# Content scores eight slots behind the position scores instead of five, in a decoder layer's relative self-attention

**Profiler page.** How to read it: one execution, slowest core, us unless ns; L and a number is a source line. 1 busy time by engine, 2 the same in 40 slices (tenths; PEclk the granted TensorE clock), 3 DMA queues, 4 the chain that set the end, 5 groups by cost and what they waited for, 6 DMA issues and landing times. The chain is left out here.

```text
span 2763.8 us, 57100 instructions
## 1 busy us (share of the span) xinstructions
PE 2233.4 (81%) x20980; PEld 1808.0 (65%) x20980; DVE 1872.8 (68%) x3583; ACT 1606.7 (58%) x2307; POOL 500.3 (18%) x820
## 2 busy tenths in 40 slices
PE   7878887888887878778788778887867799797994
PEld 3556666666676666656666666666645577597993
DVE  5547777776776776766667777776778677664564
ACT  3356676666666666666666666666633466543551
POOL 1011111111111111111111111111101200157034
PEclk9968899888889898897888998898788899878997
DMA  7789999999999999998999999999840300114454
GB/s 272 271 296 336 334 351 333 319 324 308 334 325 325 329 335 316 325 327 310 316 327 328 335 335 334 318 336 320 315 148 0 156 1 0 38 57 157 132 172 132
DMA packets 233838, 713.55 MB, mean 258 GB/s; under 512 B 34427, under 2 KB 71791, under 8 KB 232559
## 3 DMA queue, kind: packets, MB, share of 16 engines
q1 hardware_dynamic: 207471, 649.25, 66.1%
q0 software_dynamic: 26112, 60.87, 8.1%
HBM read 345.61 MB, written 364.38 MB: 257 GB/s over the span
## 5 line engine op out<-in xcount | busy, mean ns | idle before, releaser
L587 DVE CUSTOM_DVE_ANT_0 sc<-pa,bd 128x1024 f32<-128x1024 f32 x512 | 626.6, 1224 | 455.3 <-issue 364.7
L547 ACT ACTIVATE sc<-sc,mn 128x1024 f32<-128x1024 f32 x512 | 588.5, 1150 | 393.3 <-DVE mn L587 388.1
L580 DVE COPY pt<-pp 128x512 f32<-128x512 f32 x1024 | 666.6, 685 | 100.4 <-PE pp L511 96.0
L554 ACT ACTIVATE ub<-pu 128x1152 f32<-128x1152 f32 x512 | 575.4, 1124 | 236.3 <-PE pu L469 234.4
L511 PE MATMUL pp<-ident_sb,sc 128*128 128x128 f32 x4096 | 668.5, 316 | 0.2 <-ACT sc L547 0.2
L469 PE MATMUL pu<-rp,qv 48*128 48x384 f32 (+2 forms) x1920 | 469.7, 367 | 234.1 <-DVE mn L587 216.1
L511 PEld LDWEIGHTS pp<-ident_sb,sc 128*128 128x128 f32 x4096 | 527.2, 161 | 122.0 <-issue 121.5
L469 PEld LDWEIGHTS pu<-rp,qv 48*128 48x128 f32 x1920 | 324.9, 211 | 261.7 <-issue 240.2
L530 PE MATMUL po<-pt,vh 128*32 128x128 f32 x8192 | 375.9, 308 | 143.0 <-DVE pt L580 136.3
L473 PE MATMUL pa<-kk,qu 48*128 48x512 f32 x1024 | 418.6, 492 | 0.0
L530 PEld LDWEIGHTS po<-pt,vh 128*32 128x32 f32 x8192 | 215.1, 119 | 288.9 <-DVE pt L580 261.7
(11 more groups left out here) (209 smaller groups left out, 2695.5 us busy)
## 6 DMA issues: line engine op xcount, KB each, us to landing
ring<-ub SPq DMA_DIRECT2D x512, 576.0 KB, 4.7
bd<-ring SPq DMA_DIRECT2D x512, 512.0 KB, 6.1
qsplit<-parts SPq DMA_DIRECT2D x48, 512.0 KB, 4.1
qv<-qsplit POOLq DMA_DIRECT2D x192, 64.0 KB, 3.9
kk<-qsplit POOLq DMA_DIRECT2D x192, 64.0 KB, 4.1
qu<-qsplit POOLq DMA_DIRECT2D x192, 64.0 KB, 6.2
xsort<-zeros SPq DMA_DIRECT2D x16, 624.0 KB, 6.9
sorted_x<-xsort SPq DMA_DIRECT2D x78, 128.0 KB, 2.6
```

Source lines behind the costliest of these rows:

```text
L547: nc.scalar.activation(sc[:, g % 4, :], sc[:, g % 4, :], ACT.Exp, scale=-1.0, bias=mn[:, g % 4:g % 4 + 1]).then_inc(s_exp, 1)
L554: nc.scalar.activation(ub[:, g % 4, :].rearrange("p (c n) -> p c n", c=3), pu[:, :, 0:UB], ACT.Copy).then_inc(s_ub, 1)
L580: nc.vector.tensor_copy(pt[:, g % 2, c * 512:(c + 1) * 512], pp[:, c, :]).then_inc(s_pt, 1)
L587: nc.vector.tensor_tensor_reduce(out=sc[:, g % 4, :], in0=pa[:, :], in1=bd[:, g % 4, :], scale=1.0, scalar=3e38, op0=ALU.add, op1=ALU.min, ...
```

**Timings so far.**

| what | before |
|---|---|
| median of three runs | 2767.56 us (2751.26 to 2777.65) |
| the profiled execution | 2765.96 us, span 2763.8 us |
| mean granted TensorE clock | 0.869 of full |
| busy: TensorE, VectorE, ScalarE | 81%, 68%, 58% |
| all the core's traffic, mean | 258 GB/s; about 0.93 of the DMA engines' time from 100 to 2000 us |
| VectorE a tile in self-attention | total 1224 ns, two copies of 685 ns |
| ScalarE a tile | 1150 ns exponential, 1124 ns copy of `pu`, 273 ns of `po` |
| write of `ub`, read of `bd`, issue to landing (median) | 4.7 us, 6.1 us |
| reads of `bd` issued from 1000 to 1600 us | 162 |

**Reference program.**

```python
q = (w @ Wq.T)...; k = (w @ Wk.T)...; v = (w @ Wv.T)...     # B=4, L=1024, H=16 heads of 16
rp = (r @ Wr.T).reshape(2 * Lq - 1, H, d_head)...
AC = jnp.einsum('bhid,bhjd->bhij', q + u_bias[None, :, None, :], k)
BD = jnp.einsum('bhid,hjd->bhij', q + v_bias[None, :, None, :], rp)
BD = _rel_shift(BD)
attn = jax.nn.softmax((AC + BD) * scale, axis=-1)
out = jnp.einsum('bhij,bhjd->bhid', attn, v)
```

**Modification.** One constant: in slot s the content scores, the total and the exponential work on tiles three slots older than before. `TURN` and the number of slots follow it. The write and the read of the ring keep their distance of three steps in the sync engine's order, all buffers keep their number, and every wait keeps its form.

```diff
@@ -388,7 +388,7 @@
         ring = d["ring"]
 
         NG = NH * TPB
-        LAG = 5
+        LAG = 8
         READ = 3
         TURN = LAG + 2
         SLOTS = NG + TURN + 2
```

**Predicted.** The prediction took DMA throughput, coupled too tightly to the ring read's latency, as the bound; about 90 us back less some 6 us of filling, net 80 to 85 us, gave 2685 us, 8 in 10 between 2630 and 2765.

**After the run.** The edit saved 9.4% of the run time.

The changed kernel takes 2504.5 us (median of 4 runs, 2501.96 to 2505.97) beside 2762.5 us for the kernel before in the same comparison: a ratio of 0.906, with a 95% interval of 0.902 to 0.911. The profiled execution took 2504.54 us, span 2502.7 us, at a mean granted TensorE clock of 0.921.

What follows compares the result with a forecast made beforehand.

Steps and rivals of the forecast that it cites:

- The mechanism: Self-attention's ring read: time from issue to need grows from 5.8 to 13.5 us against a 6.1 us landing, so latency leaves the path.
- The ceiling: Self-attention: DMA throughput stays; at share 0.98 to 0.99 the slot is about 3.52 us, 512 slots giving back about 90 us.
- its own row: Profile row cited for self-attention's full-clock stretches: DMA share 1.00 at 356 GB/s, TensorE busy 6.5 of 10 us.
- the same sum: Whole kernel: about 90 us back over 512 slots, some 6 us more filling, net 80 to 85 us less.
- the stretches at full clock: Parts of self-attention where DMA engines were called full; where the clock falls to 0.69, DMA falls to 0.77 and 272 GB/s.
- strongest way to a slower time: Self-attention: TensorE gets less clock, and writes queued behind held reads restore the waiting: 2800 us; slower by over 1%, 0.07.
- VectorE's 2.59 us: VectorE's work per tile in self-attention, claimed to lie under the forecast slot of about 3.52 us.
- the three slots more of filling: Filling of the pipeline with the longer lag: three more slots, claimed to cost some 6 us.

**Why the kernel became 9.4% faster, and why the forecast was too small.**

The main cause is the time that a read has between its issue and its use: the read that brings a tile's position scores back from DRAM (the ring) for VectorE's total. A slot is the time of one tile, and the lag is how many slots a tile's content scores and total come behind its position scores. Before, the read of tile g left late in slot g+3 and was needed in slot g+5, so a tile could not be much shorter than half of (landing + 1.6 us), where the read leaves some 1.6 us after the total of its slot has begun. By the median landing that is an estimate of (6.1 + 1.6) / 2 = 3.85 us; 3.70 us were measured, so it is a rough one. In the middle of self-attention 115 of 161 totals began within 0.3 us of the landing of their own read; with the lag at eight, 16 of 189 did. There the read has four slots less 1.3 us, 10.9 us, and its landing of 9.0 us leaves the path. Moving the read's issue alone shows that this is the cause and not the order of the engines' work:

| lag | the read's slots until use | time |
|---|---|---|
| 5 | 2 (before) | 2762.5 us |
| 8 | 2 (read issued six steps behind the write) | 2811.5 us |
| 5 | 3 (read issued two steps behind the write) | 2519.7 us |
| 7 | 4 | 2509.4 us |
| 8 | 4, less the wait for its buffer (the change) | 2504.5 us |

Point by point:

- **The mechanism: right.** The forecast said that the landing leaves the path and that the DMA engines' throughput becomes the limit. VectorE's idle time before the total fell from 455.3 to 193.0 us over the run; between 900 and 1600 us the part without a named releaser fell from 139.9 to 8.4 us. What is waited for now is the write: ScalarE idles 274.9 us until one lands and frees a buffer. With the read cut to half of its rows (half of the position scores left out) the changed kernel fell to 2331.8 us (in a comparison where the kernel before took 2748.3), and with six buffers instead of four for the writes it stayed at 2511.3 us and 378 GB/s, with the waiting moved to VectorE: bytes set its pace, not the write's buffers.
- **The ceiling: wrong, and this is the step that failed.** The forecast took a DMA share of 1.00 in the kernel before as full, and allowed a rise of the share from 0.94 to 0.98 or 0.99 at the same bytes for each us of busy time, which is about 341 GB/s: 3.52 us a tile, 90 us of gain. The changed kernel moved 378 GB/s at a share of 1.02, 3.17 us a tile. The difference of 0.35 us over 512 tiles is 179 us, which is the miss (2685 forecast, 2505 measured). The share alone, at 1.02, would have made 3.70 x 0.94 / 1.02 = 3.41 us; the other 0.24 us came from less engine time for a megabyte. The forecast had a higher rate in its own row: at that row's 356 GB/s the tile is 3.70 x 325 / 356 = 3.38 us, and the same sum ends near 2608 us, still 100 us too long. The queue's own records show the two factors, each of them 600 us of the middle, first of the kernel before:

```profile
q1 hardware_dynamic: 46584, 180.28, 84.7%
```

then of the changed kernel (packets, MB, share of 16 engines):

```profile
q1 hardware_dynamic: 54163, 209.56, 92.1%
```

  A megabyte took 0.847 x 9600 / 180.28 = 45.1 us of engine time before, and 0.921 x 9600 / 209.56 = 42.2 us after. So a full engine was not an engine at its rate: packets were stretched. Counted from the trace's packet records in the same 600 us, a write packet of 4608 bytes took a median of 178 ns in both kernels, but about 17% of them took over 1.2 times that before and about 4% after. With the lag at five and the read one step earlier a megabyte took 42.0 us too, and with the lag at eight and the old two slots 45.3 us, so with the full read the stretching went with the two slots and not with the lag. Why fewer packets are slow when more is queued was not tried. The reduced kernel with the lag at eight shows the same from the other side: a share of 0.98 to 1.01 at only 327 to 338 GB/s, with VectorE busy 92% and hardly a wait for a transfer.
- **Whether bandwidth or latency bound the kernel before: misread in part.** The forecast saw the wait for the landing, but called the DMA engines full in the stretches at full clock. With the read halved and the lag left at five, the DMA share fell to 0.83 and the kernel still took 2605.9 us, 11.8% more than with the lag at eight. The loop through the landing held it: 99 of 173 totals began within 0.3 us of their read's landing, none of 210 with the lag at eight. At the median landing of 4.8 us the loop gives (4.8 + 1.6) / 2 = 3.2 us a tile, beside 600 / 174 = 3.45 us measured, while the engines could do 2.80. So the formula is a rough guide: by it the shorter landing (4.8 instead of 6.1 us) should have saved 0.65 us a tile, and 0.25 us were saved.
- **The clock: the other way.** The forecast's strongest way to a slower time had TensorE granted less clock as its work came closer together. In the middle of self-attention the granted clock rose from 0.87 to 0.95, so the part at 1.2 GHz fell from 26% to 10%; with the read halved and the lag at eight it was 2.4 GHz throughout, with TensorE busy 91%. What fell before the clock did was activity: in the halved kernel at lag five TensorE was busy 0.83 and 0.81 us of two stretches of 2 us (clock 1.00, then 0.90), and the next stretch of 2 us had a clock of 0.50. This agrees with the Trainium skill, "TensorE: Matmul & The Clock Gate", section "Part 1: The HAM clock gate", by which the throttled clock is the default and activity releases it. From 1020 to 1030 us the clock was 1.2 GHz, TensorE was busy all the time and DMA carried only 178 GB/s. The waits thus cost twice, once while they last and again as tiles of TensorE's slow pace. How much of the 258 us is the clock's and how much the wait's own was not separated.
- **VectorE's 2.59 us and the three slots more of filling: small, as forecast.** The engines' pace was met only with the bytes cut, at 2.80 us a tile. The first total starts 8.9 us later in the changed kernel (163.7 instead of 154.8 us), where the forecast had 6 us.

The direction and the wait that left were forecast for the right reason. What stays open: why packets are stretched less when the queue is kept full, the clock's own part of the gain, and most of the 1.8% by which the kernel with lag eight and the read's two slots (2811.5 us) lies above the kernel before.

**What to carry to other kernels.**

In a software pipeline through DRAM, count for each transfer the slots from issue to use, multiply by the tile time that you hope for and not by the one you have, and compare with the landing: here two slots were too few, three gave 94% of the gain, and issuing the read one step earlier in the sync engine's order would have done for that what the longer lag did. A DMA share of 1.00 is no proof of a bandwidth limit: look who waits for what, and cut the bytes to find out. If TensorE waits a little it may lose its clock too, so a gap on TensorE can be worth more than its length.

**What the runs showed of the hardware.**

- The same traffic mix ran at 330 to 356 GB/s in stretches of 10 us with a DMA share of about 1.00 before (0.99 to 1.01), and at 376 to 378 GB/s over 600 us with more in flight: 376 with landings of 7.0 us for the write and 7.4 us for the read instead of 4.7 and 6.1, 378 with 10.0 and 9.0 us. Beyond that, more in flight gave nothing: 378 GB/s with the writes landing in 11.1 us.
- The DMA share does not tell the rate: 0.94 at 325 GB/s, 1.02 at 378 GB/s, and 0.98 to 1.01 at 327 to 338 GB/s with half of the read left out.
- The granted clock does not follow TensorE's mean busy share. From 1000 to 1600 us it was 0.86 with TensorE busy 80% (lag eight, the read two slots before its use) and 0.86 at 86% (half the read, lag five), but 0.96 at 83% (lag five, the read three slots before its use), 0.95 at 87% (the change) and 1.00 at 91% (half the read, lag eight). The two low ones are the kernels in which the read has two slots.
